# The delta-rule stage of a transformer step: six doublings and filters on TensorE in place of 63 substitution steps and element-wise filters

### Which function is being tuned?

```python
q = silu(causal_dwconv(hs @ Wq, conv_w_q))      # 4 taps per channel
k = silu(causal_dwconv(hs @ Wk, conv_w_k))
v = silu(causal_dwconv(hs @ Wv, conv_w_v))
beta = sigmoid(hs @ Wb)
q, k = l2norm(q), l2norm(k)
A = where(strictly_lower, (k * beta) @ k.T, 0)
u = inverse(eye + A) @ (v * beta)               # the delta rule, here without chunks
delta_out = where(lower, q @ k.T, 0) @ u
local_short = causal_dwconv(v, fir_short_w)     # 5 taps per channel
local_long = causal_dwconv(v, fir_long_w)       # 64 taps per channel
stats = mean, variance, mean of |x|, L2 norm, of each of the four branches per head
probs = softmax(mlp([hs, stats]) / temp), floored
o = mix of local_short, local_long, delta_out, v by probs, + gate * local_short
y = rmsnorm(o) @ Wo
```

### What does the change do?

The matrix inverse is applied in six doublings. X holds, for two heads on either half of the partitions, v * beta beside the negated matrix of key products; at each level two products per head on TensorE make the next matrix (hop_y, merged by VectorE into a masked transposed matrix LT with copy_predicated) and the next X (hop_x, copied out of PSUM by ScalarE). The 4-tap filters become four products whose weights are the projection times the tap, made ahead on GpSimd. The 5-tap filter and 48 of the 64 taps of the long one become products of a window of v with a diagonal 64x64 matrix, two halves of the channels side by side; these matrices come from DRAM (fir_long is 2 MB) behind the last transposes of the second cross-attention. The first 16 taps are multiplied and halved on GpSimd. The results lie with tokens and a pair of heads on the 128 partitions, so the statistics and the mix take half the columns; statistics of the short filter and of v are taken between the levels, those of the delta output and the long filter after. Not shown in the cut diff: the new shapes of the mix, sigmoid by tanh, the means left as sums with their 1/32 put into the weights, the host's packing of the new arrays.

```diff
--- before.py
+++ after.py
@@ -37,11 +37,14 @@
 AH, AD = 16, 8
 DH, DD = 4, 32
 FIR_S, FIR_L, TAPS = 5, 64, 4
-ACT_TAPS = 16
+LEVELS = 6
+BRANCHES = [3, 0, 2, 1]
 QK_BANKS = ((0, 1), (4, 5))
 
 GATE_BANKS, DOWN_BANKS = (2, 3, 4, 5), (6, 7, 0, 1)
 WARM = [0, 2, 6, 6, 6, 6]
+POOL_TAPS = 16
+FIR_AT = (32, 36, 40, 44, 48, 52, 56, 58)
 FLOOR = 0.08
@@ -421,6 +441,10 @@
             load("out1", wo[:], "wo1")
             for n in range(STEPS):
                 turn(1, n)
+            load("conv", conv_w.rearrange("p i k d -> p (i k d)"), "conv")
+            load("conv", levels.rearrange("p l t -> p (l t)"), "levels")
+            load("fir", fir_short.rearrange("p k d -> p (k d)"), "fir_short")
+            load("fir", fir_long.rearrange("p k d -> p (k d)"), "fir_long")
             sp.wait_ge(sem("result"), 1)
             sp.dma_start(dram["out"], out_s).then_inc(sem("stored"), 16)
             sp.wait_ge(sem("stored"), 16)
@@ -677,6 +701,9 @@
             dve.wait_ge(sem("ln_rstd"), i + 1)
             dve.tensor_scalar(xn[:], x[:], mv[:, 0:1], rstd[:], ALU.subtract, ALU.mult).then_inc(sem("ln_xn"), 1)
             dve.wait_ge(sem("ln_turned"), i + 1)
+            if i == 4:
+                dve.tensor_copy(xpad[:, TAPS - 1:], ps[:, 7, 0:S]).then_inc(sem("ln_xnT"), 1)
+                return
             dve.tensor_copy(xnT[:], ps[:, 7, 0:P]).then_inc(sem("ln_xnT"), 1)
             dve.wait_ge(sem("ln_xnT"), i + 1)
 
@@ -1050,64 +1064,128 @@
+            pe.wait_ge(sem("d_convw"), 1)
...
+            def conv(i, bank, col):
+                for k in range(TAPS):
+                    for side in range(2):
+                        rows = slice(side * S, (side + 1) * S)
+                        ins = pe.matmul(ps[rows, bank, col:col + S], conv_w[:, i, k, rows], xpad[:, k:k + S],
+                                        start=(k == 0), stop=(k == TAPS - 1))
+                return ins
+
+            def fir(first, last):
+                for k in range(first, last):
+                    for side in range(2):
+                        rows = slice(side * S, (side + 1) * S)
+                        ins = pe.matmul(ps[rows, 7, 0:S], vpad[rows, k:k + S], fir_long[rows, k, :], start=(k == POOL_TAPS),
+                                        stop=False)
+                return ins
+
+            def by_head(bank, left, right):
+                for h in range(DH):
+                    dims, side = slice(h * DD, (h + 1) * DD), h // 2
+                    ins = pe.matmul(ps[side * S:(side + 1) * S, bank + h % 2, 0:S], left[dims, :], right[dims, :],
+                                    start=True, stop=True)
+                return ins
+
+            def hop_y(level):
+                for a in range(2):
+                    for side in range(2):
+                        rows = slice(side * S, (side + 1) * S)
+                        ins = pe.matmul(ps[rows, 1, a * S:(a + 1) * S], X[rows, a, DD:], LT[rows, level, a, :],
+                                        start=True, stop=True)
+                ins.then_inc(sem("d_hop"), 1)
+
+            def hop_x(level, right, width):
+                for a in range(2):
+                    for side in range(2):
+                        rows = slice(side * S, (side + 1) * S)
+                        ins = pe.matmul(ps[rows, 0, a * width:(a + 1) * width], LT[rows, level, a, :],
+                                        right[rows, a, 0:width], start=True, stop=True)
+                return ins
+
+            conv(0, 0, 0)
+            conv(1, 0, S).then_inc(sem("d_given"), 1)
+            for side in range(2):
+                rows = slice(side * S, (side + 1) * S)
+                pe.matmul(ps[rows, 1, S:2 * S], W("wb")[:, rows], xpad[:, TAPS - 1:], start=True, stop=True)
+            conv(2, 1, 0).then_inc(sem("d_given"), 1)
+            stay_warm(pe, 6, 2)
+            pe.wait_ge(sem("d_dve"), D_DVE["sq"])
+            pe.matmul(ps[:, 2, 0:2 * S], C("block32"), sq, start=True, stop=True).then_inc(sem("d_given"), 1)
+
+            pe.wait_ge(sem("d_act"), D_ACT["v"])
+            loaded(pe, "fir")
+            for side in range(2):
+                rows = slice(side * S, (side + 1) * S)
+                pe.matmul(ps[rows, 6, 0:S], vpad[rows, FIR_L - 1:], ident[rows, rows], start=True, stop=True)
+            for k in range(FIR_S):
+                for side in range(2):
+                    rows = slice(side * S, (side + 1) * S)
+                    at = FIR_L - FIR_S + k
+                    ins = pe.matmul(ps[rows, 6, S:2 * S], vpad[rows, at:at + S], fir_short[rows, k, :], start=(k == 0),
+                                    stop=(k == FIR_S - 1))
+            ins.then_inc(sem("d_given"), 1)
+            pe.wait_ge(sem("d_dve"), D_DVE["r"])
+            for side in range(2):
+                rows = slice(side * S, (side + 1) * S)
+                ins = pe.matmul(ps[rows, 5, 0:S], R[rows, :], ident[rows, rows], start=True, stop=True)
+            ins.then_inc(sem("d_given"), 1)
+            fir(POOL_TAPS, FIR_AT[0])
+            pe.wait_ge(sem("d_dve"), D_DVE["kbeta"])
+            by_head(3, qkh[:, 1, :], kbneg).then_inc(sem("d_given"), 1)
+            by_head(0, kbneg, qkh[:, 1, :]).then_inc(sem("d_given"), 1)
+            fir(FIR_AT[0], FIR_AT[1])
+            for level in range(LEVELS - 1):
+                pe.wait_ge(sem("d_lt"), level + 1)
+                pe.wait_ge(sem("d_x"), level + 1)
+                hop_y(level)
+                hop_x(level, X, DD + S if level < LEVELS - 2 else DD).then_inc(sem("d_hop"), 1)
+                if level == 0:
+                    pe.wait_ge(sem("d_dve"), D_DVE["qhat"])
+                    by_head(3, qkh[:, 1, :], qkh[:, 0, :]).then_inc(sem("d_given"), 1)
+                fir(FIR_AT[level + 1], FIR_AT[level + 2])
+            pe.wait_ge(sem("d_lt"), LEVELS)
+            pe.wait_ge(sem("d_x"), LEVELS)
+            hop_x(LEVELS - 1, w, DD).then_inc(sem("d_given"), 1)
+            fir(FIR_AT[LEVELS], FIR_AT[LEVELS + 1])
+            pe.wait_ge(sem("d_dve"), D_DVE["bm"])
+            pe.wait_ge(sem("d_x"), LEVELS + 1)
+            for a in range(2):
+                for side in range(2):
+                    rows = slice(side * S, (side + 1) * S)
+                    ins = pe.matmul(ps[rows, 2, a * DD:(a + 1) * DD], Bm[rows, a, :], u_s[rows, a, :], start=True,
+                                    stop=True)
+            ins.then_inc(sem("d_given"), 1)
+            fir(FIR_AT[LEVELS + 1], FIR_L)
+            pe.wait_ge(sem("d_first"), 1)
+            for side in range(2):
+                rows = slice(side * S, (side + 1) * S)
+                ins = pe.matmul(ps[rows, 7, 0:S], fir_first[rows, :, 0], ident[rows, rows], start=False, stop=True)
+            ins.then_inc(sem("d_given"), 1)
+            stay_warm(pe, 0, 8)
...
-            stay_warm(pe, 7, 10)
-            for g in range(8):
-                if g == 0:
-                    pe.wait_ge(sem("d_khat"), 2)
-                else:
-                    pe.wait_ge(sem("d_z"), g)
-                w = S - 8 * g
-                pe.matmul(ps[:, g, 0:8 * w], C("block32"), Z[:, g, 0:8 * w], start=True,
-                          stop=True).then_inc(sem("d_given"), 1)
-
-            pe.wait_ge(sem("d_subst"), 38)
-            pe.matmul(ps[0:S, 0, 0:DH * S], qkh[:, 1, :], qexp.rearrange("p h t -> p (h t)"), start=True,
-                      stop=True).then_inc(sem("d_given"), 1)
-            pe.transpose(ps[0:S, 2, 3 * D:4 * D], vpad[:, FIR_L - 1:], ident)
-
-            pe.wait_ge(sem("d_taps"), FIR_S + ACT_TAPS)
-            for k in range(FIR_S):
-                pe.matmul(ps[0:S, 2, 0:D], short[:, k, :], ident, start=(k == 0), stop=(k == FIR_S - 1))
-            stay_warm(pe, 3, 4)
-            pe.wait_ge(sem("d_firp"), 1)
-            for k in range(4):
-                pe.matmul(ps[0:S, 2, D:2 * D], firp[:, :, k], ident, start=(k == 0), stop=(k == 3))
-            pe.wait_ge(sem("d_subst"), S - 1)
-            pe.transpose(ps[0:S, 1, 0:D], R, ident).then_inc(sem("d_given"), 1)
...
@@ -1222,31 +1299,26 @@
                             lower(pool, 1, n)
                         if 12 <= n < 28 and n % 2 == 0:
                             quantise_weights((n - 12) // 8, (n - 12) // 2 % 4)
-
-            pool.wait_ge(sem("d_vcopied"), 1)
-            taps = firp[:, :, 0:TAPS]
-            pseq(pool.tensor_tensor(taps, windows(qkv_pad[2], TAPS),
-                                    W("conv_v").unsqueeze(1).broadcast_to([P, S, TAPS]), ALU.mult))
-            pseq(pool.tensor_tensor(taps[:, :, 0:2], taps[:, :, 0:2], taps[:, :, 2:4], ALU.add))
-            pool.tensor_tensor(cv[:, 2, :], taps[:, :, 0], taps[:, :, 1], ALU.add).then_inc(sem("d_vconv"), 1)
-
-            pool.wait_ge(sem("d_khat"), 1)
-            for g in range(1, 8):
-                key_products(pool, g).then_inc(sem("d_z"), 1)
-
-            pool.wait_ge(sem("d_v"), 1)
-            rest = FIR_L - ACT_TAPS
```

(231 more changed lines are left out.)

137 lines of the change are left out of this document (45 added, 92 removed).

### Where does the old version spend its time?

One profiled execution on the slowest core, in us unless ns is written; L12 is line 12 of the kernel. 1 busy time (PEld: TensorE's weight loads), 2 busy tenths in 40 slices (PEclk: granted clock), 3 DMA queues, 4 the chain that ended last, 5 costly groups with the idle time before them and its releaser, 6 DMA issues.

```text
span 454.1 us, 11496 instructions
## 1 busy us (share of the span) xinstructions
PE 406.9 (90%) x4493; PEld 321.3 (71%) x4493; DVE 341.5 (75%) x927; ACT 286.5 (63%) x558; POOL 220.4 (49%) x141
## 2 busy tenths in 40 slices
PE   6988999999989999989888999999999999874776
PEld 3956777777767788889656776777776889753575
DVE  2688888888877886447599989888888764488653
ACT  3366888888878876334187897988898651260220
POOL 1177879878845620010014698874665100169110
PEclk9799999999999999999999999999999999995989
DMA  8689897989999889600049999999999900000000
GB/s 321 254 230 177 146 168 134 178 155 219 167 227 238 178 149 398 243 0 5 1 89 192 168 191 191 188 174 193 197 188 194 157 4 1 1 0 0 2 0 3
DMA packets 185781, 64.95 MB, mean 143 GB/s; under 512 B 181168, under 2 KB 181376, under 8 KB 184960
## 3 DMA queue, kind: packets, MB, share of 16 engines
q1 hardware_dynamic: 185440, 63.18, 70.2%
q10 hardware_dynamic: 288, 1.05, 0.7%
HBM read 18.76 MB, written 0.03 MB: 41 GB/s over the span
## 4 chain that ended last, share of the span: by engine, by line
PE 32%; DVE 31%; POOL 10%; ACT 8%; issue 8%; DMA 8%; SPq 2%; DVEq 0%; POOLq 0%; ACTq 0%
DVE probs L563 13%; PE ps L475 9%; DMA probsT<-halves 7%; PE ps L443 7%; PE ps L690 4%; ACT probs L507 4%; POOL halves L539 3%; DVE probsT L592 3%; ACT halves L514 2%; DVE U L581 2%; POOL moe L1244 2%; PE ps L455 2%; PE ps L976 2%; SPq L395 2%; DVE den L576 1%
## 5 line engine op out<-in xcount | busy, mean ns | idle before, releaser
L539 POOL TENSOR_TENSOR halves<-probs,halves 128x896 f16<-128x896 f32 x67 | 126.5, 1891 | 83.4 <-ACT halves L514 82.6
L443 PE MATMUL ps<-ctxT_parts,GT_parts 128*128 128x512 f16 (+1 forms) x672 | 145.4, 353 | 11.5 <-DVE negmax L563 9.5
L475 PE MATMUL ps<-ctxN,probsT 128*128 128x128 f16 x2352 | 149.3, 219 | 6.5 <-DMA probsT<-halves 4.0
L475 PEld LDWEIGHTS ps<-ctxN,probsT 128*128 128x128 f16 x2352 | 139.2, 98 | 21.0 <-issue 6.1
L507 ACT ACTIVATE probs<-probs,shifted 128x896 f32<-128x896 f32 x112 | 115.5, 1032 | 12.3 <-DVE shifted L568 12.3
L443 PEld LDWEIGHTS ps<-ctxT_parts,GT_parts 128*128 128x128 f16 x672 | 60.2, 98 | 63.8 <-DVE negmax L563 14.3
L514 ACT CAST halves<-probs 128x896 f16<-128x896 f32 x92 | 84.9, 923 | 0.1
L563 DVE CUSTOM_DVE_ANT_0 probs<-ps,zero,negmax 128x896 f32<-128x896 f32 x56 | 67.5, 1205 | 1.5 <-PE ps L443 1.3
L563 DVE CUSTOM_DVE_ANT_0 probs<-ps,maskb,negmax 128x896 f32<-128x896 f32 x56 | 67.5, 1205 | 1.2 <-POOL halves L539 0.7
L581 DVE SCALAR_TENSOR_TENSOR U<-U,alpha,ps 128x128 f32<-128x128 f32 x112 | 38.4, 343 | 32.8 <-PE ps L475 32.6
L690 PE MATMUL ps<-cst 128*128 128x128 f32 x454 | 61.5, 286 | 0.0
(11 more groups left out here) (347 smaller groups left out, 388.8 us busy)
## 6 DMA issues: line engine op xcount, KB each, us to landing
moe<-in_ctxT SPq DMA_DIRECT2D x7, 448.0 KB, 8.1
moe<-in_mask SPq DMA_DIRECT2D x6, 448.0 KB, 10.8
moe<-in_gateT SPq DMA_DIRECT2D x2, 1024.0 KB, 9.3
moe<-in_upT SPq DMA_DIRECT2D x2, 1024.0 KB, 10.8
moe<-in_downT SPq DMA_DIRECT2D x2, 1024.0 KB, 12.7
probsT<-halves SPq DMA_TRANSPOSE x92, 4.7
wv<-in_wv SPq DMA_DIRECT2D x2, 512.0 KB, 4.9
wo<-in_wo SPq DMA_DIRECT2D x2, 512.0 KB, 5.7
```

Of the source, the lines that this page charges most:

```text
L443: ins = pe.matmul(ps[:, 2 * b + h, 0:width], GT_parts[:, g_part, r * P:(r + 1) * P], ctxT_parts[:, keys:keys + width], start=(g_part == 0 ...
L475: ins = pe.matmul(ps[:, bank, 0:D], probsT_parts[:, b, p_part, k * P:(k + 1) * P], ctxN_parts[:, at:at + D], start=(p_part == 0 and c_part ...
L539: eng.tensor_tensor(halves_of(L, n)[:, 1, :], probs[:, n % BUFS, :], halves_of(L, n)[:, 0, :], ALU.subtract).then_inc(lower_of(L, n)[0], 1)
```

### How fast was the old version?

| quantity | value |
|---|---|
| time, median of 3 runs | 455.37 us (453.78 to 457.92) |
| the profiled execution: its own time | 456.18 us |
| the profiled execution: span in the trace | 454.1 us |
| mean granted clock of TensorE, share of full speed | 0.977 |
| PE busy / VectorE busy / ScalarE busy / GpSimd busy | 406.9 / 341.5 / 286.5 / 220.4 us |
| instructions | 11496 |

### What did the forecast say?

The stage was taken as bound by a chain of small dependent operations, not a pipeline. Gains of 15, 2 and 1 us sum to 18 us, against about 0.5 us of extra work: 438 us, range 432.5 to 444 us.

### Did it help?

New time over old: 0.9607, so faster.

The changed kernel takes 438.55 us (median of 4 runs, 436.12 to 439.68), the kernel before 456.41 us (4 runs, 453.78 to 457.92). The ratio is 0.9607, with a 95% interval of 0.9541 to 0.9674: 17.9 us faster. The profiled execution took 436.12 us, the shortest of the four, with a span of 434.0 us; the one before took 456.18 us with 454.1 us. So the two spans differ by 20.1 us, a little more than the medians.

The account below looks back on a forecast made before the run.

Parts of the forecast that it names:

- the two strands end together: Delta stage, before the last statistics: VectorE's 63 substitution steps and GpSimd's long filter end almost together; the change removes both.
- The new strand: Delta stage, key normalisation to last statistics: 28.2 us become about 13 us, 15 us gained.
- A doubling: Delta stage: one level, two rounds of four products and a copy out of PSUM, takes an estimated 1.4 us.
- the 32 filter products ahead of the key products: Delta stage, ahead of the doubling levels: they cost some 2.5 us of TensorE, partly hidden.
- The last two statistics: End of the delta stage: statistics of the last two branches follow the levels, near 3 us, on shorter tiles.
- filters folded into the projections: Before the key normalisation: eight VectorE tap steps go, 16 products come, saving about 2 us.
- GpSimd's work on its 16 taps: Delta stage: GpSimd's product and halvings take about 5 us in all, beside the doubling levels.
- the mix on half the columns: Behind the delta stage's statistics: the mix on half the columns saves about 1 us.
- extra GpSimd work in the attention pipeline: Attention pipeline: about 0.5 us of added GpSimd work, counted against the gain.
- the new loads: Behind the attention pipeline's last transposes: 3 MB of new loads have some 15 us to land.

### Why was the prediction right, and what was off in it?

The forecast was 438 us in a range of 432.5 to 444 us; the kernel took 438.55 us, against 456.41 us before. The main cause of the gain is that the change takes away two dependent strands which ran side by side to nearly the same moment, 63 substitution steps on VectorE and the long filter on GpSimd, and puts six short rounds on TensorE in their place. From the turned input to the turned statistics the delta stage went from 36.1 to 19.3 us. Leaving out 55 of the 63 steps alone made the old kernel 2.8 us slower (458.36 us; TensorE then stood idle for 11.7 us ahead of the filter's last products, and its granted clock was 0.50 when they came), cutting GpSimd's filter to 4 taps alone changed nothing (455.78 against 455.57 us), and both together took it to 445.22 us, with the stage 12.1 us shorter. The other 4.7 us of the stage come from the parts around the strands.

- That the two strands end together, so that only taking both pays, held. Times are counted from the product that turns the stage's normalised input. With the steps cut, the wait for GpSimd's last halving ended 27.98 us after the turned input, against 28.00 us before; with the filter cut, VectorE's last step ended at 28.45 us, as before, and the stage lost only 0.6 us.
- The new strand was put at 13 us from the normalised keys to the statistics, in place of 28.2 us. It took 11.95 us (398.35 to 410.30 us), so the gain there was 16.3 us, not 15. A doubling was put at 1.4 us and took 1.28 (402.08 to 403.36 us); the 32 filter products ahead of the key products were put at 2.5 us and took 1.87 us, and all but 0.1 us of that passed while VectorE was still making the keys. The last two statistics, put near 3 us, took 2.9 us. Not all of these 16.3 us are the strands: in the old kernel without them, 10.9 us passed from the keys to the delta output and 5.2 us from there to the turned statistics, and the changed kernel needed 8.6 and 3.4 us. In these two stretches the changed kernel has merged key products and takes the statistics of two branches between the doublings, but no run tried either alone.
- The step that missed: filters folded into the projections were to save 2 us before the normalised keys. They saved 0.5 us (7.84 us before, 7.35 us after). The tap steps did go, but GpSimd's work on its 16 taps now starts as soon as v is there and runs from 393.86 to 399.13 us, ahead of the doublings and not beside them as forecast. VectorE's v times beta, which reads two tiles of SBUF, took 2.12 us beside it; two more took 0.83 and 0.77 us. With GpSimd begun later and nothing else changed they took 0.22 to 0.23 us, and the keys were ready after 5.6 us, 2.2 us sooner than in the kernel before, which is the 2 us forecast. The stage became only 0.9 us shorter by it, as the normalisation of q was then held instead, and the time did not fall (439.02 against 438.55 us). The forecast had counted GpSimd's work as running beside the rest for free. The Trainium skill, "SBUF — State Buffer", section "Who interferes with whom", says that a VectorE instruction with two SBUF inputs contends with a GpSimd instruction that reads SBUF, and that the ports they share are locked for one of them, by order of issue. The trace agrees: GpSimd's product and its first two halvings ended at 396.14, 397.46 and 398.26 us, and the three held operations, each issued after one of them, ended within 0.1 us of these ends, at 396.21, 397.54 and 398.35 us.
- About 1 us for the mix on half the columns held. From the turned statistics to the end of GpSimd's last operation before the output product it took 8.00 us in the old kernel (7.95 and 8.01 us in the two with one strand cut) and 7.01 us in the changed one (7.02 us with GpSimd later). With both strands cut it took 8.4 us, at a granted clock of 0.50 from 420 to 424 us. These marks take in the gate too, so the 1.0 us is that of gate and mix together. In the whole part behind the statistics it is hard to see: that part took 24.6 to 26.7 us in the four traces with the old code and 23.7 and 25.1 us in the two with the new one.
- 0.5 us of extra GpSimd work in the attention pipeline can't be seen either: the start of the stage differs by 2 us between runs of the same code. TensorE waited for none of the new loads; the largest, 2 MB, was issued at 359.7 us and landed 10.5 us later, over 20 us before it was needed.

The total was right partly because two errors, 1.5 us too much before the keys and 1.3 us too little behind them, cancelled.

### What carries over to other kernels?

Where two strands of dependent work end together, price a change by what is left when both are gone: taking out either one alone is worth nothing here, and the pair was worth 12 us of stage. A chain of n dependent vector steps that is linear in its unknowns can become log n rounds of small products; here 18.0 us of steps (15.8 us busy, 2.2 us idle) became 7.7 us from the start of the key products to the end of the last round (398.47 to 406.12 us), with most of the filter's products fitted into the copies between the rounds. No run has the doublings without the other changes, so their worth alone is not known. Work moved to GpSimd "in parallel" has a price for VectorE's operations with two SBUF inputs, so the place to look for is where VectorE waits or reads PSUM. Here the price was 0.9 us of stage, and moving the work was not seen in the time.

### What did the runs show of the hardware that was not expected?

- Taking work away made the kernel slower. With 55 substitution steps left out, TensorE's short products moved forward, it stood idle until the long filter came, its clock was at 0.50 until about 430 us, and the stage took 2.3 us longer in the traced execution, the slowest of ten. Of these, 1.3 us were warm-up products, slow at that clock, that ran on after the statistics were ready.
- VectorE's substitution steps in the kernel before, which read one input from PSUM, took 0.22 to 0.28 us beside a busy GpSimd and the same 0.22 to 0.28 us with GpSimd's filter cut, where GpSimd was idle for most of them. Operations one column wider than the widest step, with both inputs in SBUF, took 0.77 to 2.12 us beside GpSimd in the changed kernel, and 0.22 to 0.23 us with GpSimd begun later.
- In the changed kernel ScalarE's root, the last of the statistics, ended at 410.02 us, but TensorE was in a product of the gate (0.44 us) until 410.30 us, which had stood behind warm-up products (1.98 us). So the filler may have cost up to 0.3 us here; this was only read, and ends of products are modelled in the trace.
